# Rotating the PSUM ring of the first feed-forward product and moving one matmul group out of a layer-norm gap, in a fused sequence-mixing and feed-forward layer

## The chip, the cores and the metric

The kernel runs on 8 cores of one Trainium2 chip. Every core works on 2048 tokens of its own and no core waits for another. The metric is the device time of the slowest core, in microseconds (us). Each core has a TensorE (PE in the profile, with its weight loads as PEld), a VectorE (DVE), a ScalarE (ACT), a GpSimd (POOL) and a SyncE (SP); in this kernel the last two mainly issue DMAs.

## The reference

`x` is 2 x 8192 tokens of 1024 features.

```
h   = x @ W_in.T + b_in
s_t = s_(t-1) * decay + B_p * h_t          (a scan over the tokens)
o   = (C_p * s) @ W_out.T + b_out
a   = layernorm(o) * gamma + beta
x1  = layernorm(x + a)
f   = gelu(x1 @ Wq_fc.T + b_fc + 2 * (x1 @ A_fc.T) @ B_fc.T)       (4096 features)
f   = f @ Wq_proj.T + b_proj + 2 * (f @ A_proj.T) @ B_proj.T       (1024 features)
out = layernorm(x1 + f)
```

`Wq` is a weight rounded to 8 bits with one scale per tensor.

## The kernel before, in words

A preparation rounds the two feed-forward weights, folds the low-rank product into them and writes them to DRAM as bf16. Then `emit_mega(r)` (called for r = 0 and 1) handles 1024 tokens as two tiles of 512, numbered 0 and 1. Features lie on the partitions, tokens on the free axis. One product of 128 output features by 512 tokens is a *group*: 8 matmuls of 128x512 (16 in the second feed-forward product) that add up in one PSUM bank. Eight banks exist: `pA`, `pB`, `pW[0]` to `pW[3]` (written as pW0 to pW3 below; the profile calls all four pW), `pst0` and `pbc`.

The stages of one round, in the order in which TensorE meets them:

- `stage_A(n)`: h of tile n (the names end in 0 or 1 for the tile). `sxt` is cast to `sbfA` on ACT, beta is added to `sxt` in place by 8 ACT instructions (`add_beta`), and 8 groups e = 0 to 7 with the weights `swin` go to `pA` (even e) and `pB` (odd e). `stage_A_evac(p, e)` moves a bank to `sut` on ACT. Group e cannot start before group e-2 has left its bank.
- `stage_B(n)`: 8 scans `sstb` on DVE, the first fed by `sut` of e = 0. `stage_y(n)`: one DVE product. `stage_C(n)`: 8 groups with the weights `swout` in pW0 to pW3, moved to `sot` on ACT.
- `stage_D_head` and `stage_D_tail`: the first two layer norms. Both call `ln_stats`.
- `fc_quarter(q)`: 8 groups m = 8q to 8q+7 of the first feed-forward product. `FCRING[m % 4]` names the bank. A gelu on ACT moves it to `sG`. `pj_half`: 8 groups j of 16 matmuls, banks `PJRING[j % 4]` = pW2, pW3, pA, pB, added to `gaf` by ACT (first half) or DVE (second half).
- `ln3_fire(r, sub)`: the last layer norm of a tile, with `ln_stats`, four DVE instructions on `gaf` and two DMAs out.

`ln_stats` runs: a square on ACT and a cast on DVE; 16 matmuls of one column into `pst0`; then a chain on single rows: ACT square, DVE subtract (`pst`), ACT table load, ACT logarithm, ACT exponential (`srow_ab`), DVE product (`srow_ab`). After these it calls `mid_hook`, if there is one, and then the *broadcasts*: a `pbc` matmul pair, ACT copy `sab`, a second `pbc` matmul pair, ACT copy `smub`. What `mid_hook` emits thus stands in each engine's queue between the row chain and the broadcasts.

At the end of round 0 the next round is begun: `load_x(0, ...)`, the load of `swin`, group e = 0 of `stage_A(0)`, and then `ln3_fire(0, 1)` with a hook that holds further work of `stage_A(0)`. Round 1 starts with what is left of it. In round 0 `stage_A(0)` is emitted whole.

The order of work is written out by hand. `Prog.emit` puts each instruction at the end of its engine's list and derives the semaphore waits from the tile names. It also puts a *drain* of the engine ahead of an instruction that reads or writes a tile which the same engine has written since its last drain:

```
if sem_name == e and not is_dma:
    if val > 0:
        need_drain[0] = True
    return
...
if need_drain[0]:
    dirty_hit = any(k in self.dirty[e] for k in reads) or any(
        k in self.dirty[e] for k in writes)
```

On TensorE that is so where a bank comes round again; the drain clears the list of dirty banks. In a ring of four banks one group in four has a drain ahead of it, in `stage_A` one in two.

All of these instructions carry line 132 in the profile, that of the emitter, so rows are told apart by their tiles.

Of the kernel before, what the change touches and what calls it, by code (L numbers as in the profile page):

```python
# [18 lines left out]
NCH = D // 128  # L19
# [145 lines left out]
def build_nc():  # L165
# [25 lines left out]
    es = contextlib.ExitStack()  # L191
    with es:
# [45 lines left out]
        pA = ps("pA", [128, 512])  # L238
        pB = ps("pB", [128, 512])
        pW = [ps(f"pW{i}", [128, 512]) for i in range(4)]  # L240
# [336 lines left out]
        def load_x(n, src_ap):  # L577
            p = n % 2
            P.emit("q", "dma_start", out=sxt2[p][:], in_=src_ap,
                   reads=[f"sxt{p}", f"bfA{p}"], writes=[f"sxt{p}"], sem="xd")  # L580

        def stage_A_evac(p, e):
            pX, pk = (pA, "pA") if e % 2 == 0 else (pB, "pB")
            P.emit("s", "activation", sut2[p][:, e, :], pX[:],
                   AF.Identity, bias=sBb[:, e:e + 1], scale=col(C_BP, e),
                   reads=[pk, "sBb", "sv"], writes=[f"su{p}_{e}"])

        def stage_A(n, add_beta=True, es=None, emit_cast=True,
                    emit_evac=True):
            p = n % 2  # L590
            xk, bk = f"sxt{p}", f"bfA{p}"
            if emit_cast:
                P.emit("s", "activation", sbfA2[p][:], sxt2[p][:],
                       AF.Identity, reads=[xk], writes=[bk])
            if add_beta:
                for c in range(NCH):
                    P.emit("s", "activation", sxt2[p][:, c, :],
                           sxt2[p][:, c, :], AF.Identity,
                           bias=col(C_BET, c),
                           reads=[xk, "sv"], writes=[xk])  # L600
            for e in (range(NCH) if es is None else es):
                pX, pk = (pA, "pA") if e % 2 == 0 else (pB, "pB")
                for k in range(NCH):
                    P.emit("t", "matmul", pX[:],
                           swin[:, k, e * 128:(e + 1) * 128],
                           sbfA2[p][:, k, :],
                           start=(k == 0), stop=(k == NCH - 1),
                           accum=(k > 0), reads=["swin", bk], writes=[pk])
                if emit_evac:
                    stage_A_evac(p, e)  # L610
# [71 lines left out]
                       reads=zkeys[4 * h:4 * h + 4] + ["smub"],  # L682
                       writes=zkeys[4 * h:4 * h + 4])

        FCRING = [(pA, "pA"), (pB, "pB"), (pW[0], "pW0"), (pW[1], "pW1")]
        PJRING = [(pW[2], "pW2"), (pW[3], "pW3"), (pA, "pA"), (pB, "pB")]

        def fc_quarter(q, pieces, jjs=None):
            for jj in (range(8) if jjs is None else jjs):
                m = 8 * q + jj  # L690
                pX, pk = FCRING[m % 4]
                for k in range(NCH):
# [63 lines left out]
        def ln3_fire(r, sub, mid_hook=None):  # L756
            zsl = slice(sub * TT, (sub + 1) * TT)
            zkeys = [f"sz{sub}_{c}" for c in range(NCH)]
            toff = r * 2 * TT + sub * TT
            ln_stats(sz[:, :, zsl], zkeys, gsq, sstk[0:4], gob[:], sstk[4:8],  # L760
                     mid_hook=mid_hook)
            for h in range(2):
                cs = slice(4 * h, 4 * h + 4)
                hb = lambda ap2d: ap2d.rearrange(
                    "p (a n) -> p a n", a=1).broadcast_to([128, 4, TT])
                hk = afk[4 * h:4 * h + 4]
                P.emit("v", "tensor_tensor", gaf[:, cs, :], sz[:, cs, zsl],
                       hb(sab[:]), ALU.mult,
                       reads=zkeys[4 * h:4 * h + 4] + ["sab"], writes=hk)
                P.emit("v", "tensor_tensor", gaf[:, cs, :], gaf[:, cs, :],  # L770
                       hb(smub[:]), ALU.subtract,
                       reads=hk + ["smub"], writes=hk)
                P.emit("g", "dma_start", out=yout_d[:, cs, toff:toff + TT],
                       in_=gaf[:, cs, :], reads=hk,
                       writes=[f"yout{r}{sub}{h}"], sem="out")

        def wload(eng, sem, dst, src, wkeys, hkeys):
            P.emit(eng, "dma_start", out=dst[:], in_=src,
                   reads=wkeys + hkeys, writes=hkeys, sem=sem)

        def emit_mega(r):
# [37 lines left out]
            if r == 0:  # L819
                stage_A(0)  # L820
            else:
                for _e in (1, 2):
                    stage_A_evac(0, _e)
                stage_A(0, emit_cast=False, es=range(3, NCH))
            stage_A(1)
            if r == 0:
                wload(ldg, "wd", swout, wout_d, ["wsc_wo"], ["swout"])
# [31 lines left out]
                emit_evac=False))  # L859
# [23 lines left out]
                emit_evac=False))  # L883
# [12 lines left out]
            if r + 1 < ROUNDS:  # L896
                t1n = (r + 1) * 2 * TT
                load_x(0, xr[:, :, t1n:t1n + TT])
                wload("q", "wd", swin, win_d, ["wsc_wi"], ["swin"])
                stage_A(0, add_beta=False, es=[0], emit_evac=False)  # L900

                def _mh():
                    stage_A(0, add_beta=False, es=[1], emit_cast=False,
                            emit_evac=False)
                    stage_A_evac(0, 0)
                    stage_A(0, add_beta=False, es=[2], emit_cast=False,
                            emit_evac=False)
                ln3_fire(r, 1, mid_hook=_mh)
            else:
                ln3_fire(r, 1)  # L910

# [4 lines left out]
        for r in range(ROUNDS):  # L916
            emit_mega(r)
# [93 lines left out]
```

How the kernel before makes its waits and increments, by code:

```python
        def thunk(eng, wait_list=wait_list, drain=drain, method=method,  # L126
                  args=args, kwargs=kwargs, sem_h=sem_h, d=d):
            for s_h, v in wait_list:
                eng.wait_ge(s_h, v)
            if drain:
                eng.drain()
            ins = getattr(eng, method)(*args, **kwargs)
            ins.then_inc(sem_h, d)
# [8 lines left out]
            def thunk(eng, e=e, snap=snap):  # L142
                for o in snap:
                    if o != e and snap[o] > 0:
                        eng.wait_ge(self.sem[o], snap[o])
                eng.drain()
# [774 lines left out]
        def final_wait(eng, total_out=total_out):  # L921
            eng.wait_ge(P.sem["out"], total_out)
```

## Time and profile before

| what | value |
|---|---|
| median of 2 runs | 1240.2 us (1237.76 and 1242.64) |
| the profiled execution, its own time | 1240.93 us |
| its span on the slowest core (core 1) | 1239.4 us |
| spans of the 8 cores | 1225.6 to 1239.4 us |
| PE, DVE, ACT busy | 770.9, 476.8 and 465.3 us (62%, 38%, 38% of the span) |

The span runs from a core's first to its last instruction; 1.5 us of the execution's time lie around it. A timeline row gives start, duration, engine, operation, output and inputs, count, and in square brackets the idle time of the engine before it and what ended it. Starts are those of the core named. An instruction's end is often later than the next one's start, since both are pipelined; for the pace of TensorE starts are to be compared.

### The profile page before, as it was taken

Reading aid. Unit: us, or ns where it says so; the run is one execution under the profiler, and the core shown is the slowest. Engines: PE = TensorE matmul, PEld = TensorE weight load, DVE = VectorE, ACT = ScalarE, POOL = GpSimd, SP = SyncE. Lnnn points to the kernel's source line nnn. Section 1 sums busy time; section 2 is a strip of 40 time slices with the busy share of each in tenths; the row PEclk is TensorE's granted clock in tenths of the full one; section 3 lists DMA queues with packets and bytes.
Section 4 is the critical chain, followed back from the end, with each engine's and each line's share of the span. In section 5 each row is a group of like instructions: output and inputs, shape, how many; then the busy total and the mean of one; then the engine's idle time right before and its main releaser. Section 6 shows DMA issues by size and latency. Waiting matters only on the chain.

```text
span 1239.4 us, 9392 instructions; the slowest of 8 cores (1225.6 to 1239.4 us)
## 1 busy us (share of the span) xinstructions
PE 770.9 (62%) x3002; PEld 292.5 (24%) x3002; DVE 476.8 (38%) x401; ACT 465.3 (38%) x550; POOL 58.2 (5%) x93
## 2 busy tenths in 40 slices
PE   0010054035327565686999899868568699989992
PEld 0000000010013221232344334323123233433430
DVE  0650069745505607407313020475650622303043
ACT  1011399059715522441431423264244244142402
POOL 0011000012200000000000010000000000000000
PEclk9999999999998877797899999989679789999995
DMA  7953379712352250441270258043043225214101
GB/s 201 336 184 108 131 264 312 240 58 110 115 198 68 91 182 0 136 136 68 68 245 27 69 173 301 1 136 136 1 136 113 91 68 186 86 68 136 68 1 68
DMA packets 50579, 158.49 MB, mean 128 GB/s; under 512 B 2674, under 2 KB 2804, under 8 KB 48468
## 3 DMA queue, kind: packets, MB, share of 16 engines
q1 hardware_dynamic: 26980, 73.85, 17.8%
q0 software_dynamic: 18352, 73.57, 17.4%
q10 hardware_dynamic: 5200, 10.49, 2.7%
q8 instruction: 25, 0.41, 0.1%
q14 instruction: 22, 0.18, 0.0%
HBM read 128.70 MB, written 29.36 MB: 128 GB/s over the span
## 4 chain that ended last, share of the span: by engine, by line
PE 50%; DMA 18%; DVE 11%; ACT 9%; issue 5%; ACTq 4%; DVEq 2%; SPq 0%; POOL 0%; POOLq 0%
PE pW L132 23%; PE pA L132 12%; PE pB L132 11%; DMA wstg<-winT 5%; ACTq L131 4%; DMA wproje<-qbuf 3%; PE pst L132 3%; DMA wstg<-woutT 2%; ACT gsq L132 2%; DVEq L131 2%; DVE sot L132 2%; DVE sstb L132 2%; PE pbc L132 2%; DMA wraw<-wprojT 1%; DVE sxt L132 1%
## 5 line engine op out<-in xcount | busy, mean ns | idle before, releaser
L132 PE MATMUL pW<-sbfA,swout 128*128 128x512 bf16 x256 | 67.5, 427 | 38.6 <-ACT sot L132 24.5
L132 DVE TENSOR_REDUCE samax<-wraw 128x1 f32<-128x1024 f32 (+1 forms) x40 | 74.4, 1859 | 41.8 <-DMA wraw<-wfcT 33.6
L132 DVE TENSOR_TENSOR pst<-pst,srow_ab 1x512 f32<-1x512 f32 x12 | 8.5, 705 | 205.1 <-ACT srow_ab L132 160.2
L132 PE MATMUL pA<-sbfA,swin 128*128 128x512 bf16 x160 | 44.6, 429 | 61.1 <-DMA swin<-wine 36.1
L132 ACT ACTIVATE wraw<-wraw,sscal 128x1024 f32<-128x1024 f32 (+1 forms) x40 | 66.5, 1663 | 33.3 <-DVE sscal L132 33.3
L132 DVE TENSOR_SCALAR qbuf<-wraw 128x1024 bf16<-128x1024 f32 (+1 forms) x40 | 40.6, 1014 | 95.8 <-ACT wraw L132 71.2
L132 DVE TENSOR_TENSOR gaf<-pW,gaf 128x512 f32<-128x512 f32 x16 | 11.1, 691 | 164.4 <-PE pW L132 164.4
L132 PE MATMUL pst<-sid,samax 128*1 128x128 f32 x2 | 0.7, 370 | 113.7 <-DVE samax L132 113.7
L132 ACT ACTIVATE sG<-pW,sbfc,sscal 128x512 bf16<-128x512 f32 x64 | 49.8, 778 | 56.8 <-PE pW L132 55.3
L132 ACT ACTIVATE wstgb<-wstg 128x1024 bf16<-128x1024 f32 x16 | 16.9, 1055 | 118.7 <-DMA wstg<-winT 73.6
L132 PE MATMUL pW<-sscr,s 128*128 128x512 bf16 x256 | 57.9, 379 | 0.0
L132 ACT ACTIVATE sG<-pA,sbfc,sscal 128x512 bf16<-128x512 f32 x32 | 24.9, 777 | 85.6 <-PE pA L132 85.5
L132 PE MATMUL pA<-sbfcTb,safcb 16*128 16x512 bf16 x11 | 6.6, 598 | 74.1 <-ACT abt L132 71.8
L132 DVE TENSOR_TENSOR_SCAN sstb<-sdecay,smcol,sut 128x512 f32<-128x512 f32 x32 | 40.3, 1278 | 28.0 <-ACT sut L132 27.8
L132 ACT CAST abt<-pW 128x512 bf16<-128x512 f32 x84 | 49.0, 583 | 4.5
L132 PE MATMUL pW<-sG,gwout 128*128 128x512 bf16 x128 | 36.5, 437 | 20.1 <-ACT gaf L132 20.1
L132 ACT ACTIVATE sot<-pW,sv 128x512 f32<-128x512 f32 x32 | 22.0, 688 | 71.5 <-PE pW L132 38.9
L132 PE MATMUL pbc<-srow_ab,so1f 1*128 1x512 f32 (+1 forms) x56 | 33.8, 685 | 23.7 <-DVE srow_ab L132 11.7
L132 PE MATMUL pW<-sG,gb 128*128 128x512 bf16 x192 | 43.4, 379 | 4.2 <-ACT sG L132 4.2
L132 PE MATMUL pW<-sG,gx 128*128 128x512 bf16 x192 | 45.9, 382 | 0.0
L132 PEld LDWEIGHTS pW<-sbfA,swout 128*128 128x128 bf16 x256 | 26.7, 108 | 80.4 <-issue 59.0
L132 DVE TENSOR_TENSOR qbuf<-abt,qbuf 128x1024 bf16<-128x1024 bf16 (+1 forms) x40 | 40.5, 1012 | 13.3 <-ACT abt L132 10.1
(133 smaller groups left out, 1335.1 us busy)
## 6 DMA issues: line engine op xcount, KB each, us to landing
wraw<-wfcT SPq DMA_DIRECT2D x4, 4096.0 KB, 37.0
s<-wfce SPq DMA_DIRECT2D x8, 2048.0 KB, 7.9
wraw<-wprojT SPq DMA_DIRECT2D x6, 2048.0 KB, 16.4
gx<-wproje SPq DMA_DIRECT2D x6, 2048.0 KB, 9.4
gb<-wproje POOLq DMA_DIRECT2D x6, 2048.0 KB, 11.2
wfce<-qbuf POOLq DMA_DIRECT2D x8, 1024.0 KB, 8.7
wproje<-qbuf POOLq DMA_DIRECT2D x32, 256.0 KB, 2.3
gwin<-wfce SPq DMA_DIRECT2D x4, 2048.0 KB, 8.2
```

The lines of the kernel that those rows point to most:

```text
L131: eng.drain()
L132: ins = getattr(eng, method)(*args, **kwargs)
```

## The change

Two things change; no arithmetic is added or taken away.

```
-        FCRING = [(pA, "pA"), (pB, "pB"), (pW[0], "pW0"), (pW[1], "pW1")]
+        FCRING = [(pW[0], "pW0"), (pW[1], "pW1"), (pA, "pA"), (pB, "pB")]
...
-                for _e in (1, 2):
+                for _e in (0, 1):
                     stage_A_evac(0, _e)
-                stage_A(0, emit_cast=False, es=range(3, NCH))
+                stage_A(0, emit_cast=False, es=range(2, NCH))
...
                 stage_A(0, add_beta=False, es=[0], emit_evac=False)
-
-                def _mh():
-                    stage_A(0, add_beta=False, es=[1], emit_cast=False,
-                            emit_evac=False)
-                    stage_A_evac(0, 0)
-                    stage_A(0, add_beta=False, es=[2], emit_cast=False,
-                            emit_evac=False)
-                ln3_fire(r, 1, mid_hook=_mh)
+                ln3_fire(r, 1, mid_hook=lambda: stage_A(
+                    0, add_beta=False, es=[1], emit_cast=False,
+                    emit_evac=False))
```

The first edit turns the ring of `fc_quarter` by two places, in all 16 quarters of the two rounds. The second concerns the one seam between round 0 and round 1: group e = 2 and the evacuation of group e = 0 leave the gap in the layer norm and come after it.

TensorE at the seam, from the end of the statistics on (group e = 1 is the first row in both), before:

```order
L132 MATMUL pB<-sbfA0,swin 128x512 x8
L132 MATMUL pA<-sbfA0,swin 128x512 [waits sem_s]
L132 MATMUL pA<-sbfA0,swin 128x512 x7
L132 MATMUL pbc<-srow_ab,so1f 128x512 [waits sem_v]
L132 MATMUL pbc<-srow_ab,so1f 128x512 [waits sem_s]
```

and now:

```order
L132 MATMUL pB<-sbfA0,swin 128x512 x8
L132 MATMUL pbc<-srow_ab,so1f 128x512 [waits sem_v]
L132 MATMUL pbc<-srow_ab,so1f 128x512 [waits sem_s]
L132 MATMUL pA<-sbfA0,swin 128x512 [waits sem_s]
L132 MATMUL pA<-sbfA0,swin 128x512 x7
```

The 8 matmuls of group e = 2 have moved from ahead of the two broadcast products to behind them.

ScalarE at the same place, from the exponential of the row chain to the first evacuations behind the eight beta additions (`sxt0`), before:

```order
L132 ACTIVATE srow_ab<-srow_ab 1x512
L132 ACTIVATE sut0<-pA,sBb,sv 128x512
L132 COPY sab<-pbc 128x512 [waits sem_t]
L132 COPY smub<-pbc 128x512 [waits sem_t]
L132 ACTIVATE sut0<-pB,sBb,sv 128x512
L132 ACTIVATE sut0<-pA,sBb,sv 128x512
L132 ACTIVATE sxt0<-sxt0,sv 128x512 x8
L132 ACTIVATE sut0<-pB,sBb,sv 128x512 [waits sem_t]
L132 ACTIVATE sut0<-pA,sBb,sv 128x512 [waits sem_t]
```

and now:

```order
L132 ACTIVATE srow_ab<-srow_ab 1x512
L132 COPY sab<-pbc 128x512 [waits sem_t]
L132 COPY smub<-pbc 128x512 [waits sem_t]
L132 ACTIVATE sut0<-pA,sBb,sv 128x512
L132 ACTIVATE sut0<-pB,sBb,sv 128x512
L132 ACTIVATE sxt0<-sxt0,sv 128x512 x8
L132 ACTIVATE sut0<-pA,sBb,sv 128x512 [waits sem_t]
L132 ACTIVATE sut0<-pB,sBb,sv 128x512 [waits sem_t]
L132 ACTIVATE sut0<-pA,sBb,sv 128x512 [waits sem_t]
```

The evacuation of e = 0 now stands behind the two copies; ahead of the beta additions stand two evacuations as before (of e = 0 and 1, formerly of 1 and 2), and behind them six (formerly five).

TensorE where `pj_half` (second half, inputs `sG`) is followed by `fc_quarter(0)` (input `sscr`), before:

```order
L132 MATMUL pB<-sG,gb_46 128x512 [waits sem_v]
L132 MATMUL pB<-sG,gb_46 128x512 x7
L132 MATMUL pB<-sG,gx_47 128x512 x8
L132 MATMUL pA<-sscr,s 128x512 [waits sem_wd,sem_s,sem_v]
L132 MATMUL pA<-sscr,s 128x512 x3
```

and now:

```order
L132 MATMUL pB<-sG,gb_46 128x512 [waits sem_v]
L132 MATMUL pB<-sG,gb_46 128x512 x7
L132 MATMUL pB<-sG,gx_47 128x512 x8
L132 MATMUL pW<-sscr,s 128x512 [waits sem_wd,sem_s]
L132 MATMUL pW<-sscr,s 128x512 x3
```

The first group of the quarter no longer waits for DVE (`sem_v`), which empties `pA` of the group before last.

## Rows read from the trace of the kernel before

**Rows 1.** The page, part 4: the chain that ended last, whole span, by engine.
```profile
PE 50%; DMA 18%; DVE 11%; ACT 9%; issue 5%; ACTq 4%; DVEq 2%; SPq 0%; POOL 0%; POOLq 0%
```

**Rows 2.** Spans and mean granted TensorE clock of the two longest cores.
```profile
core 1: 1239.4 us, clock 0.915
core 2: 1239.3 us, clock 0.918
```

**Rows 3.** Chain that ended last, core 1, 807 to 850 us: start, us, what.
```profile
808.60 1.89 PE pA L132 x8
...
849.61 1.90 PE pB L132 x8
```

**Rows 4.** Timeline, core 1, the seam between the rounds.
```profile
807.80 0.68 DVE L132 TENSOR_TENSOR srow_ab<-pst,srow_ab 1x512 f32<-1x512 f32 x1 [2.86 <-ACT srow_ab L132]
808.60 1.89 PE L132 MATMUL pA<-sbfA,swin 128*128 128x512 bf16 x8 [3.32 <-ACT sut L132]
...
811.62 0.59 ACT L132 COPY sab<-pbc 128x512 f32<-128x512 f32 x1 [3.17 <-PE pbc L132]
...
812.43 1.14 PE L132 MATMUL pbc<-srow_ab,so1f 1*128 1x512 f32 x2 [0.89 <-ACT sab L132]
813.65 0.59 ACT L132 COPY smub<-pbc 128x512 f32<-128x512 f32 x1 [1.44 <-PE pbc L132]
...
815.07 3.57 PE L132 MATMUL pB<-sbfA,swin 128*128 128x512 bf16 x8 [1.50 <-ACT sut L132]
815.67 6.35 ACT L132 ACTIVATE sxt<-sxt,sv 128x512 f32<-128x512 f32 x8
...
821.93 0.76 ACT L132 ACTIVATE sut<-pB,sBb,sv 128x512 bf16<-128x512 f32 x1
...
822.90 1.90 PE L132 MATMUL pB<-sbfA,swin 128*128 128x512 bf16 x8 [1.69 <-ACT sut L132]
...
826.63 1.90 PE L132 MATMUL pB<-sbfA,swin 128*128 128x512 bf16 x8
```

**Rows 5.** Timeline, the same place: core 2 (two rows), then group 2 on cores 5 and 0.
```profile
804.58 3.29 PE L132 MATMUL pA<-sbfA,swin 128*128 128x512 bf16 x8 [3.31 <-ACT sut L132]
...
811.02 0.59 ACT L132 COPY smub<-pbc 128x512 f32<-128x512 f32 x1 [1.42 <-PE pbc L132]
...
803.36 3.24 PE L132 MATMUL pA<-sbfA,swin 128*128 128x512 bf16 x8 [3.31 <-ACT sut L132]
...
799.26 3.51 PE L132 MATMUL pA<-sbfA,swin 128*128 128x512 bf16 x8 [3.32 <-ACT sut L132]
```

**Rows 6.** Timeline, core 1, the broadcasts of the last layer norm (no hook there).
```profile
1220.00 2.04 PE L132 MATMUL pbc<-srow_ab,so1f 1*128 1x512 f32 x2 [5.18 <-DVE srow_ab L132]
1222.13 0.59 ACT L132 COPY sab<-pbc 128x512 f32<-128x512 f32 x1 [3.11 <-PE pbc L132]
...
1222.93 2.07 PE L132 MATMUL pbc<-srow_ab,so1f 1*128 1x512 f32 x2 [0.89 <-ACT sab L132]
1225.09 0.59 ACT L132 COPY smub<-pbc 128x512 f32<-128x512 f32 x1 [2.37 <-PE pbc L132]
```

**Rows 7.** Windows, core 1: stretch, length, busy time of PE, PEld, DVE, ACT, POOL, clock, DMA.
```profile
807.00:811.00 4.00, 2.40 (x10) 1.00 (x10) 0.68 (x1) 1.41 (x2) 0.00 (x0) 1.00 0.00 0
815.00:819.00 4.00, 3.94 (x10) 1.46 (x11) 3.91 (x2) 3.59 (x6) 0.77 (x1) 0.50 0.02 8
```

**Rows 8.** Timeline, core 1, TensorE: stage A of tile 1, groups 4 to 6.
```profile
843.88 1.89 PE L132 MATMUL pA<-sbfA,swin 128*128 128x512 bf16 x8
...
845.87 1.90 PE L132 MATMUL pB<-sbfA,swin 128*128 128x512 bf16 x8
...
847.61 1.89 PE L132 MATMUL pA<-sbfA,swin 128*128 128x512 bf16 x8
```

**Rows 9.** Timeline, core 1, TensorE: end of `pj_half`, first group of `fc_quarter(2)`.
```profile
595.05 1.89 PE L132 MATMUL pB<-sG,gx 128*128 128x512 bf16 x8
597.05 1.90 PE L132 MATMUL pA<-sscr,gwin 128*128 128x512 bf16 x8
```

## The prediction

> **What bounds the kernel now.** I read the spans of the cores first. Cores 1 and 2 end together, at 1239.4 and 1239.3 us [rows 2], so the argument has to hold for both. The chain that ended last then shows where an edit can count: half of the span is TensorE and 9% ScalarE, 18% are DMA waits [rows 1], which lie in the preparation and which nothing here touches. Both edits touch TensorE. Two questions remain: does the chain run through the seam between the rounds, and what does TensorE wait for where a quarter of the first feed-forward product begins.
>
> For the seam I read the chain in order of time [rows 3] and then the timeline [rows 4]. The chain goes through group e = 2 at 808.60, the broadcasts and copies, the eight beta additions on ScalarE, the groups left of stage A, the cast for tile 1, and the groups of tile 1 up to 849.61. So every microsecond gained or lost here reaches the end, as far as a wait behind it does not take it back. The reader should see in rows 4 that TensorE stands still for 3.32 us before group 2, until ScalarE has moved group 0 out of `pA`. That evacuation waits for nothing but its place behind the row chain. The gap is filled by the hook only at its end: the DVE row that the first broadcast needs is ready at 807.80 + 0.68 = 808.48, before group 2 has even begun. Group 2 stands in the way of the broadcast.
>
> **Seam: the broadcasts come earlier.** Call T the start of group 2 before. Core 1: T = 808.60, `smub` is copied at 813.65, T + 5.05 [rows 4]. Core 2: T = 804.58, `smub` at 811.02, T + 6.44 [rows 5]. The difference is the clock: on core 1 the 8 matmuls took 1.89 us, on core 2 3.29. Of the eight cores core 1 alone has the short form, the other seven lie between core 5's 3.24 and core 0's 3.51 [rows 5].
>
> Without group 2 the first broadcast product starts as soon as the DVE row is there, about 808.63 on core 1, which is T + 0.03. From a product's start to its copy it is 813.65 - 812.43 = 1.22 us at the full clock [rows 4] and 1225.09 - 1222.93 = 2.16 at the half [rows 6]. From the `sab` copy to the second product it is 812.43 - 811.62 = 0.81. So `smub` would be copied
>
> - at T + 0.03 + 1.22 + 0.81 + 1.22 = T + 3.28 with both products at the full clock,
> - at T + 0.03 + 2.16 + 0.81 + 2.16 = T + 5.16 with both at the half clock.
>
> Against before: core 1 gains 1.77 at best and loses 0.11 at worst; core 2 gains 3.16 at best and 1.28 at worst. Which clock? On core 1 the granted clock is 1.00 (2.4 GHz) from 807 to 811 and 0.50 (1.2 GHz) from 815 to 819 [rows 7]; what TensorE did before it fell were the one-column statistics, one group, the 3.32 us of idle time and little more. On the seven others it was low as soon as T. Group 2's own work was what raised it there again. With that gone, I expect low clocks on the seven, and a mixed case on core 1 (first product full, second half: T + 4.22, a gain of 0.83).
>
> **Seam: group 2 has to be done later.** It now starts when group 0 has been moved behind the `smub` copy. Group 3 did the same before, 815.07 - 813.65 = 1.42 us after the copy, at the low clock, while ScalarE turned to its beta additions, 6.35 us from 815.67 [rows 4]. Now groups 2 and 3 run under this cover. Two low-clock groups end at most 1.42 + 2 x 3.57 = 8.6 us after the copy; the first evacuation behind the additions starts 821.93 - 813.65 = 8.28 after it and needs only the first of the two. The cover is just long enough.
>
> Behind it, before, three groups were left (5, 6, 7): group 5 at 822.90, 9.25 after the copy, group 7 at 826.63, 12.98 after it. Now four are left. Group 4 takes the place of group 5, at 9.25, since it too waits for the first evacuation behind the additions. Group 7 comes three groups later, with one drain: 1.73 + 1.99 + 1.73 = 5.45 (a group costs 847.61 - 845.87 = 1.74 without a drain and 845.87 - 843.88 = 1.99 with one [rows 8]). That makes 14.70 after the copy, 1.72 more than 12.98.
>
> The seam's balance for group 7, and with it for the cast, the beta additions and stage A of tile 1, is the copy's shift plus 1.72: core 1 between -0.05 and +1.83, by the mixed case +0.89; core 2 between -1.44 and +0.44. I take +0.4, which is core 2's low-clock case and lies within core 1's bounds; both ends, -1.4 and +1.8, stay in the range.
>
> What else moves: VectorE's four instructions on `gaf`, and with them the output DMAs and the load of `swout` queued behind these on GpSimd, start earlier by the shift of `sab`. Nobody waits for them at the end (tile 0's scans wait for stage A's evacuations), so I count nothing. The first scan needs `sut` of group 0, now some 5 us later, but still ahead of those four instructions on VectorE, which come first in its queue. No cost.
>
> **The drains.** I followed the emitter's rule through both programs: TensorE has 107 drains before and 105 now. A drain costs 1.99 - 1.74 = 0.25 us where TensorE does not wait anyway [rows 8]. One goes in each round where `pj_half` of tile 0 is followed by group 16 of the first product: from 595.05 to 597.05 it is 2.00 us for what should be 1.74 [rows 9]. Both lie where TensorE is the chain: 2 x 0.26 = -0.5. In stage A of tile 1 of round 1 the drains change places, from groups 3, 5, 7 to 2, 4, 6, and the one at group 2 is spent behind a wait: about -0.2.
>
> **The ring's first bank.** The quarter's first groups no longer need the bank that the group before last filled. Was that a wait? The row at 597.05 carries no idle mark, and all of its 0.26 is the drain. Before, group m = 0 or 16 came a whole 16-matmul group, 3.5 us, after that bank was full, and moving a bank takes ScalarE some 0.76 [rows 4]. So nothing goes but the drain, and what follows is symmetric: the bank distances are 4 groups in both programs, and at the join back to `pj_half`, whose third group takes `pA`, the bank filled by m = 14 or 30 has had two 16-matmul groups to be emptied. I count 0, with bounds of -0.8 (four more joins of 0.2 each) and +0.3.
>
> **Sum.** +0.4 - 0.5 - 0.2 = -0.3 us, on the profiled execution's 1240.93 (span 1239.4 and 1.5 around it): 1240.6. The median of the runs shown is 1240.2, 0.7 below it; from that it makes 1239.9, my prediction. A change of 2% would be 25 us, about what a measurement of this kernel can tell from none; both edits are an order below.
>
> **The clock rule.** Seven of eight cores ran group 2 at the low clock for nearly all of its length, after 3.3 us of idle time [rows 5]. The Trainium skill ("TensorE: Matmul & The Clock Gate", section "Why this matters for your kernels") advises against idle gaps between matmul bursts, because they bring the half rate back, and so speaks against taking the filler out of this gap. By that rule the seam comes out as in the low-clock case on every core and perhaps beyond it; that is the first rival.
>
> **Rivals.**
>
> *Slower: the low clock lasts beyond the cover.* Now nothing but two product pairs of `pbc` keeps TensorE busy between group 1 and group 2. If the clock is still at the half when group 4 starts, that group takes 3.57 us instead of 1.90, 1.67 more, on top of core 1's worst case: +1.8 + 1.7 - 0.7 = +2.8, 1243.0 from the median. It decides from the point where groups 2 and 3 no longer raise it. For it: the row at 815.07 is still wholly slow after a group and four products. Against it: group 5 at 822.90 was at full speed after exactly such two groups, and 6 and 7 too.
>
> *Faster: ScalarE alone is the chain.* The chain of waits lists the beta additions and then evacuations. If groups 4 to 7 kept up with ScalarE, the 1.72 would not be paid and the copy's shift would stay, -1.8 to -3.2, with the drains -2.5 to -3.9: about 1237.0. Against it: the rows after 822.90 show TensorE's groups without idle marks and evacuations that wait for them.
>
> *Faster: the ring frees a real wait.* If each of the 8 joins into the quarters 0 and 2 cost a drain's time, and all went, that would be -2.0 together with the seam's +0.4: 1238.6. The count of drains (two fewer in all) speaks against it. And should the seam edit do nothing at all because waits for other things set the order, 0.5 to 0.7 from the drains would be left, inside my forecast.
>
> **Chances.** The forecast 0.72, its own range -1.9 to +1.5, that is 1238.3 to 1241.7. The slower rival 0.13, ScalarE as the chain 0.09, the ring's wait 0.05, something unseen 0.01. The two runs before lie 2.4 us to either side of their median, more than the whole effect, so the range is mostly theirs: 1237.0 to 1243.0. Faster by over 2% 0.01, within 2% 0.98, slower by over 2% 0.01.
>
> **What would show it.** In the new profile: the first `pbc` pair begins about 0.15 us after the DVE row; the pair takes 2.0 us on most cores, not 1.1; groups 2 and 3 run at the low clock under the beta additions; the step from `smub` to group 7 is 14.7 us instead of 13.0; the step into group 16 in tile 0 is 1.74, not 2.00; the third group after each join carries the drain instead of the first. I would be wrong if group 4 were slow, if an idle mark stood before a group of a quarter, or if the step from T to the last group of tile 1 (41.0 us on core 1) changed by more than 2 us.

## The result, and the profile after

The changed kernel is slower by about a quarter of a per cent: a median of 1246.2 us over 43 runs against 1243.15 for the kernel before over 42 runs on the same chips, ratio 1.0023 (95% interval 1.0015 to 1.0031), +2.9 us. The forecast was -0.3 us, its own range -1.9 to +1.5. It is within 2%, as given 0.98, but the loss lies outside the forecast's own range. 1246.2 also lies above the high end of 1243.0; about 3 us of that are the kernel before, which took 1243.15 here where 1240.2 was shown then. The profiled execution took 1247.54 us.

The page, part 4 (chain that ended last, by engine), after:

```profile
PE 48%; DMA 18%; DVE 12%; ACT 9%; issue 5%; DVEq 4%; ACTq 3%; SPq 0%; POOLq 0%; POOL 0%
```

Spans and mean granted clock, after:

```profile
core 3: 1245.8 us, clock 0.919
...
core 5: 1245.1 us, clock 0.917
```

Against [rows 1, 2] TensorE has less of the chain (48% for 50%), and two cores end near 1245 instead of 1239. The first question is whether the seam did it. The timeline of core 3 there, after:

```profile
808.33 0.68 DVE L132 TENSOR_TENSOR srow_ab<-pst,srow_ab 1x512 f32<-1x512 f32 x1 [2.86 <-ACT srow_ab L132]
809.16 2.04 PE L132 MATMUL pbc<-srow_ab,so1f 1*128 1x512 f32 x2 [3.35 <-DVE srow_ab L132]
...
814.25 0.59 ACT L132 COPY smub<-pbc 128x512 f32<-128x512 f32 x1 [2.37 <-PE pbc L132]
...
815.66 3.17 PE L132 MATMUL pA<-sbfA,swin 128*128 128x512 bf16 x8 [1.50 <-ACT sut L132]
...
818.67 1.89 PE L132 MATMUL pB<-sbfA,swin 128*128 128x512 bf16 x8
...
823.48 1.90 PE L132 MATMUL pA<-sbfA,swin 128*128 128x512 bf16 x8 [2.92 <-ACT sut L132]
...
828.95 1.89 PE L132 MATMUL pB<-sbfA,swin 128*128 128x512 bf16 x8
```

This is the picture that the prediction drew. The first pair starts 0.15 us after the row's end, takes 2.04 (the low clock), `smub` comes 814.25 - 808.33 = 5.92 after the start of the DVE row (predicted: 0.80 + 5.16 = 5.96), and group 7 comes 828.95 - 814.25 = 14.70 after `smub` (predicted 14.7). Group 3 is already at the full clock, so the cover was looser than thought.

The drain that the ring saves in tile 0 is saved too. TensorE of core 4, last rows of `pj_half` and first of group 16, after:

```profile
586.98 1.89 PE L132 MATMUL pB<-sG,gx 128*128 128x512 bf16 x8
588.70 3.62 PE L132 MATMUL pW<-sscr,gwin 128*128 128x512 bf16 x16
```

That is 1.72 us where [rows 9] have 2.00.

So the listed terms came, and the kernel is slower. The loss lies elsewhere, in `ln3_fire(r, 0)`, the last layer norm of tile 0, some 300 us behind the seam in round 1 and some 100 us ahead of it in round 0. It shows when VectorE's instructions of all eight cores are laid side by side. Three steps, each from start to start:

- S1, from the cast `gob<-sz` to the row `pst<-pst,srow_ab` (two quarters of tile 1's first product on TensorE, then the statistics);
- S2, from the row product `srow_ab` to the first `gaf<-sz,sab` (TensorE finishes the hook's groups, then the first broadcast);
- S3, from the fourth `gaf` instruction to the first `gaf<-pW,gaf` of the second half.

On every core they come in one of few combinations (us):

```
            S1     S2     S3      sum
normal     35.7    4.5   51.5    91.7
late       36.0    5.7   51.5    93.2
mixed      35.3    5.2   51.5    92.0
```

(The sum leaves out what lies between S2 and S3 and is the same everywhere.) S3 is longer than 51.5 on some cores (below). The late form does not occur in the profile of before (that of its repeat, e3, has it on two cores in round 0); after has it on four cores in round 0 and on five in round 1. Core 4, round 1, after:

```profile
1095.59 3.60 ACT L132 ACTIVATE gsq<-sz 128x4096 bf16<-128x4096 f32 x1
...
1102.91 3.09 PE L132 MATMUL pW<-sG,gwout 128*128 128x512 bf16 x8
1103.76 0.70 DVE L132 TENSOR_TENSOR pst<-pst,srow_ab 1x512 f32<-1x512 f32 x1 [33.70 <-ACT srow_ab L132]
...
1107.33 0.68 DVE L132 TENSOR_TENSOR srow_ab<-pst,srow_ab 1x512 f32<-1x512 f32 x1 [2.86 <-ACT srow_ab L132]
...
1112.33 0.58 ACT L132 COPY sab<-pbc 128x512 f32<-128x512 f32 x1 [5.15 <-PE pbc L132]
1113.06 2.29 DVE L132 TENSOR_TENSOR gaf<-sz,sab 128x2048 f32<-128x2048 f32 x1 [5.04 <-ACT sab L132]
...
1118.31 0.77 POOL L132 DMA_DIRECT2D youtT<-gaf  x1 [120.38 <-DVE gaf L132]
...
1123.00 1.26 ACT L132 ACTIVATE gaf<-pW,sbpb 128x512 f32<-128x512 f32 x2 [8.08 <-DMA youtT<-gaf]
```

The granted clock of the same core in windows (stretch, length, PE, PEld, DVE, ACT, POOL busy, clock, DMA share, GB/s), after:

```profile
1099.00:1103.00 4.00, 3.59 (x16) 0.98 (x17) 0.00 (x0) 0.19 (x1) 0.00 (x0) 0.50 0.00 0
1103.00:1107.00 4.00, 4.00 (x14) 1.56 (x15) 0.70 (x1) 2.91 (x4) 0.00 (x0) 0.70 0.00 0
...
1115.00:1119.00 4.00, 4.00 (x20) 1.82 (x19) 3.82 (x3) 0.00 (x0) 0.69 (x1) 1.00 0.00 0
```

The statistics ran wholly at the low clock (0.50), and most of the hook's first 8 matmuls did too (3.09 us, where 8 take 1.9 at the full clock). `sab` waited 5.15 us, because the hook's groups stand ahead of the broadcast and so end later. The chain on VectorE from there leads to the output DMA at 1118.31, and ScalarE's `gaf<-pW`, which needs the space that this DMA reads, stands still for 8.08 us. TensorE cannot go on without it.

The normal form is to be seen in the kernel of experiment e2 (the seam edit alone), core 7, round 1:

```profile
1098.99 3.60 ACT L132 ACTIVATE gsq<-sz 128x4096 bf16<-128x4096 f32 x1
1102.81 0.59 PE L132 MATMUL pst<-gsq,socd 128*1 128x512 bf16 x1 [4.32 <-ACT gsq L132]
...
1106.02 1.90 PE L132 MATMUL pW<-sG,gwout 128*128 128x512 bf16 x8
1106.88 0.70 DVE L132 TENSOR_TENSOR pst<-pst,srow_ab 1x512 f32<-1x512 f32 x1 [33.41 <-PE pW L132]
...
1114.25 0.59 ACT L132 COPY sab<-pbc 128x512 f32<-128x512 f32 x1 [3.96 <-PE pbc L132]
...
1116.23 3.41 PE L132 MATMUL pA<-sG,gwout 128*128 128x512 bf16 x8
1120.23 0.77 POOL L132 DMA_DIRECT2D youtT<-gaf  x1 [118.53 <-DVE gaf L132]
1124.94 1.27 ACT L132 ACTIVATE gaf<-pW,sbpb 128x512 f32<-128x512 f32 x2 [7.96 <-DMA youtT<-gaf]
```

Windows of the same core:

```profile
1103.00:1106.00 3.00, 3.00 (x15) 0.77 (x11) 0.00 (x0) 0.00 (x0) 0.00 (x0) 0.56 0.00 0
...
1116.00:1120.00 4.00, 4.00 (x12) 1.48 (x12) 3.82 (x3) 0.59 (x1) 0.00 (x0) 0.59 0.00 0
```

Here too the clock is low for several microseconds, but in two pieces. The second (0.59 from 1116 to 1120, the 8 matmuls that took 3.41) lies behind the broadcasts, and what it delays is ready before ScalarE's 7.96 us of waiting for the output DMA end. It costs nothing. From the square `gsq` to the output DMA it is 1120.23 - 1098.99 = 21.24 us here and 1118.31 - 1095.59 = 22.72 in the late form: 1.5 us. From the DMA's issue to ScalarE's resumption it is 4.7 us in both, so in round 1 these 1.5 us stay. In round 0 most of them come back before round 1: from the cast `gob<-sz` of round 0 to that of round 1 it is 409.7 us on core 0 of after, which has the late form in round 0, and 410.0 on its cores 1, 4, 6 and 7, which do not.

On the longest cores the output DMA also lands later. Core 3 of after and core 2 of before, round 1, from issue to ScalarE's resumption:

```profile
1128.74 0.77 POOL L132 DMA_DIRECT2D youtT<-gaf  x1 [120.83 <-DVE gaf L132]
1135.91 1.27 ACT L132 ACTIVATE gaf<-pW,sbpb 128x512 f32<-128x512 f32 x2 [10.55 <-DMA youtT<-gaf]
```

```profile
1124.71 0.77 POOL L132 DMA_DIRECT2D youtT<-gaf  x1 [121.02 <-DVE gaf L132]
...
1130.62 1.27 ACT L132 ACTIVATE gaf<-pW,sbpb 128x512 f32<-128x512 f32 x2 [9.29 <-DMA youtT<-gaf]
```

7.17 us after, 5.91 before, against 4.69 on core 4 above. In steps, core 3 of after against core 2 of before: in round 0 S1 + S2 41.7 for 40.2 and S3 54.7 for 52.6, the seam +0.2, from there to the last layer norm of tile 0 in round 1 -0.7, its four `gaf` instructions -0.4, S3 56.8 for 54.0: 1.5 + 2.1 + 0.2 - 0.7 - 0.4 + 2.8 = 5.5 us. With 0.9 that core 3 was behind at the first of these steps it makes 6.4 of the 6.5 between the spans of 1239.3 and 1245.8. Single executions differ by more than the medians do, so this says where time lies, not how large the effect is.

One profile below, that of the ring alone, has a lower granted clock on four cores throughout round 1; of it only round 0 is read.

### The profile page after: what moved, and what is told of

It is laid out like the page before. It is cut to its first block, busy times and chain, and to the rows that moved or that the text cites. A ratio compares the mean times of both kernels' runs of the same rounds, so it can differ in the third digit from the quotient of the medians.

```text
span 1245.8 us, 9391 instructions; the slowest of 8 cores (1227.8 to 1245.8 us)
## 1 busy us (share of the span) xinstructions
PE 769.1 (62%) x3002; PEld 292.5 (23%) x3002; DVE 477.2 (38%) x401; ACT 465.3 (37%) x550; POOL 58.0 (5%) x93
## 4 chain that ended last, share of the span: by engine, by line
PE 48%; DMA 18%; DVE 12%; ACT 9%; issue 5%; DVEq 4%; ACTq 3%; SPq 0%; POOLq 0%; POOL 0%
PE pW L132 23%; PE pA L132 11%; PE pB L132 10%; DMA wstg<-winT 5%; DVEq L131 4%; DMA wproje<-qbuf 3%; PE pst L132 3%; ACTq L131 3%; ACT gsq L132 2%; DMA wstg<-woutT 2%; PE pbc L132 2%; DVE sot L132 2%; DVE sstb L132 2%; ACT sxt L132 2%; DVE samax L132 2%
## 5 line engine op out<-in xcount | busy, mean ns | idle before, releaser
L132 PE MATMUL pW<-sscr,s 128*128 128x512 bf16 x256 | 64.1, 406 | 17.6 <-ACT sscr L132 16.9
L132 PE MATMUL pW<-sG,gwout 128*128 128x512 bf16 x128 | 39.3, 462 | 25.1 <-ACT gaf L132 25.1
L132 PE MATMUL pbc<-srow_ab,so1f 1*128 1x512 f32 (+1 forms) x56 | 35.7, 719 | 28.0 <-DVE srow_ab L132 15.6
L132 DVE TENSOR_TENSOR_SCAN sstb<-sdecay,smcol,sut 128x512 f32<-128x512 f32 x32 | 40.6, 1280 | 29.6 <-ACT sut L132 29.3
L132 PE MATMUL pst<-gsq,socd 128*1 128x512 bf16 x96 | 32.3, 497 | 21.5 <-ACT gsq L132 21.1
```

Of the source, the lines that this page charges most:

```text
L132: ins = getattr(eng, method)(*args, **kwargs)
```

## The experiments

Five rounds each; ratios are to the kernel before on the same chip, with 95% intervals.

**e1: the ring edit alone.**

```
-        FCRING = [(pA, "pA"), (pB, "pB"), (pW[0], "pW0"), (pW[1], "pW1")]
+        FCRING = [(pW[0], "pW0"), (pW[1], "pW1"), (pA, "pA"), (pB, "pB")]
```

> The ring edit alone (FCRING starts with pW0, pW1); the seam between the rounds is as before. Theory A, the loss of 2.9 us lies at the seam: this kernel is 0.5 us faster than before (two drains fewer, 0.26 us each), ratio 0.9996. Theory B, the loss lies in the ring, through other times of waits and transfers in the feed-forward part: 2 to 3.5 us slower, ratio 1.002 to 1.003, with rows of the seam as before.

Measured 1242.31 us, ratio 1.0021 (1.0004 to 1.0038): +2.6 us, as theory B has it.

**e2: the seam edit alone** (the diff of the change without its first two lines).

> The seam edit alone (group e = 2 and the evacuation of e = 0 behind the layer norm's broadcasts); the ring is as before. Theory A (loss at the seam or made there): 3 to 3.5 us slower, ratio 1.0025 to 1.003. Theory B (loss in the ring): within 0.5 us of before. In both the step from the row product of the layer norm to the last scan of tile 1 is about 47.6 us, as on seven of the eight cores before, and group 7 starts 14.7 us after the smub copy.

Measured 1235.59 us, 0.9968 (0.9953 to 0.9984): faster by 0.3%, 4.0 us (2.0 to 5.8). Neither theory foresaw a gain. Group 7 starts 14.7 us after the `smub` copy on all eight cores, as expected.

**e3: the kernel before again**, as a control.

> The kernel before, once more, as a control: ratio 1.000 within 0.001. By either theory nothing else. It shows how the spans of the eight cores, and the waits for the output DMA where the second tile's projection starts, vary without any edit: if the two-peaked wait (51.5 us on most cores, 54 to 57 on one or two) comes from the distance in time between two cores and not from the edit, it appears here with the same frequency.

Measured 1239.38 us, 0.9999 (0.9982 to 1.0017). Here S3 reaches 52.5 us at most.

**e4: the changed kernel again.**

> Both edits, once more: ratio 1.0015 to 1.003 if the first measurement holds. Theory A: as e2 within 0.7 us. Theory B: as e1 within 0.7 us. If the two parts add up, the sum of the excesses of e1 and e2.

Measured 1243.03 us, 1.0027 (1.0008 to 1.0047). The two edits don't add up: -0.32% and +0.21% give +0.27%. With the ring edit in, the seam edit's gain is gone. The loss is the ring's, which was to save 0.5 us of drains and cost nothing.

**e5: both edits, with drains forced back** to the three places per round where only the old ring has them.

```
+        if e == "t" and self.force_t:
+            need_drain[0] = True
+            self.force_t = False
```

In `emit_mega`, `P.force_t = True` stands ahead of group 16 of tile 0, of group 0 of tile 1 and of group 16 of tile 1.

> Both edits, and in addition three forced drains a round on TensorE (ahead of groups 16 of tile 0, 0 of tile 1 and 16 of tile 1), so that every drain stands at the same place in the order as in the kernel with the seam edit alone; the banks stay turned. Theory D, the ring costs through where and when TensorE's drains fall (they set how the end of a quarter lies to the clock's falls): about 1235.6 us on the chip of the first four, as the seam edit alone, ratio 0.997 to before. Theory K, it costs through the banks themselves: 1243, ratio 1.002 to 1.003, 0.5 us above both edits.

Measured 1237.85 us, 0.9977 (0.9957 to 0.9997). The new banks with the old drains are as fast as the seam alone, within the intervals. It is theory D: not the banks cost, but the drains that are missing. A kernel with fewer drains is slower.

**e6: both edits, and 14 useless matmuls** ahead of the statistics of tile 0's last layer norm, to keep TensorE's clock up. Their results are overwritten.

```
+            if sub == 0:
+                for i in range(14):
+                    P.emit("t", "matmul", pbc[:], s1[:, i % 8, 0:128],
+                           sscr[:, i % 8, :], start=True, stop=True,
+                           accum=(i > 0), reads=["s1", "sscr0", "sscr1"],
+                           writes=["pbc"])
```

> Both edits, and 14 matmuls without use (128x512 into pbc) in the idle time of TensorE ahead of the statistics of the last layer norm of tile 0, in both rounds (work is added, the output is unchanged). Theory C, the ring costs because these statistics and the broadcasts behind them run at the low clock more often: the steps over them come down from 36.0 + 5.7 us to 35.3 + 4.5 on all cores, and the time by 1.5 to 3.5 us below both edits. Theory O, the ring costs through the wait of the next projection for the output DMA: the time stays within 1 us of both edits.

Measured 1236.71 us, 0.9982 (0.9960 to 1.0005). On all eight cores and in both rounds S1 + S2 is 34.3 + 4.5: no late and no mixed form is left, and the statistics are 1.4 us shorter than in the normal one. But two cores had S3 of 54.3 and 56.7 in round 1, so the DMA's part is not touched by it. Against both edits (1.0023, and 1.0027 in e4) this is about 5 us faster; theory C had 1.5 to 3.5.

**e7: both edits, and tile 0's last layer norm writes in place** (to `sz`), so that `gaf` is free at once and nobody waits for the output DMA.

```
+                dst = sz[:, cs, zsl] if sub == 0 else gaf[:, cs, :]
```

`dst` replaces `gaf[:, cs, :]` in the two products and in the DMA. **e8** has the same with the seam edit alone, and **e11** with the kernel before.

> Both edits, and the last layer norm of tile 0 writes its result into sz instead of gaf, so that the evacuations of the next projection into gaf no longer wait for the output DMA. Theory O (ring's cost is this wait, above all on the later core of a pair): 3 to 6 us below both edits, and equal to e8 within 1 us. Theory C or D: some 1 to 3 us below both edits, by what the wait costs in any version, but still 1.5 to 4 us above e8.

Measured 1231.58 us, 0.9927 (0.9900 to 0.9954), some 12 us below both edits, more than either theory had.

> The seam edit alone with the same redirection of the output. Theory O: equal to e7 within 1 us. Theory C or D: 1.5 to 4 us below e7. Against the seam edit alone it gains what the wait costs there, 0.5 to 3 us.

Measured 1233.14 us, 0.9938 (0.9915 to 0.9961): not below e7, against theories C and D.

> The kernel before, with the result of tile 0 written into sz instead of gaf. If the wait for the output DMA is what turns lost clock into lost time in every version, this one lies with e7 and e8, ratio 0.993 to 0.995, and the step over the next projection is 50.4 or 48.7 us instead of 51.5 to 56.8. If the seam edit has a worth of its own beside the wait, e8 is faster than this by more than 1 us.

Measured 1232.06 us, 0.9929 (0.9902 to 0.9957). With the wait gone, three kernels that spread from 0.9968 to 1.0027 lie within 0.0011 of each other. Each interval is some 0.0027 wide to either side, so no worth of either edit can be told apart any more, but up to 3 us could hide. The gain of the in-place write is not all in S3, which falls by 1.1 us a round on most cores: the seam, from the cast `gob<-sz` to `smcol<-sstb`, is 56.2 us on all cores of e11 against 58.3 on four and 57.6 on three of before. The timeline of e7, core 1, round 1, shows a late form that costs nothing:

```profile
1100.26 3.09 PE L132 MATMUL pW<-sG,gwout 128*128 128x512 bf16 x8
...
1109.67 0.59 ACT L132 COPY sab<-pbc 128x512 f32<-128x512 f32 x1 [5.14 <-PE pbc L132]
...
1111.53 1.90 PE L132 MATMUL pA<-sG,gwout 128*128 128x512 bf16 x8
1112.17 1.27 ACT L132 ACTIVATE gaf<-pW,sbpb 128x512 f32<-128x512 f32 x2
```

`sab` is as late as in the kernel after, but `gaf<-pW` now carries no idle mark and comes 2.5 us after `sab` instead of 10.7, and TensorE's 8 matmuls are at the full clock. Within these three steps the low clock now costs the same, early or late:

```
without the wait      S1     S2     S3      sum
normal               35.7    4.5   50.4    90.6
late                 36.0    5.7   48.7    90.4
mixed                35.3    5.2   50.4    90.9
```

With the wait, what is lost ahead of the output DMA stays lost (93.2), and what is lost behind it is free (91.7).

**e9: both edits and one forced drain a round**, ahead of group 16 in tile 0; **e10: both edits and forced drains ahead of groups 0 and 16 in tile 1 only**. Together they are e5.

> Both edits, with one forced drain a round, ahead of group 16 of tile 0 only: the 0.26 us that the ring saves there are given back, the drains of tile 1 stay where the ring puts them. If what the ring saves in tile 0 is what moves the end of the quarters against the clock, this one is as the seam edit alone (ratio 0.997 to 0.998, step over statistics and broadcasts 35.7 + 4.5 us on most cores). If it is tile 1's drains, it is as both edits (1.002 to 1.003, 36.0 + 5.7 on most cores).

Measured 1237.48 us, 0.9968 (0.9945 to 0.9992).

> Both edits, with two forced drains a round, ahead of groups 0 and 16 of tile 1 only; tile 0 keeps the saving. The mirror of e9: 0.997 to 0.998 if tile 1's drains are the cause, 1.002 to 1.003 if tile 0's saving is, between the two if both take part.

Measured 1244.21 us, 1.0029 (1.0007 to 1.0052). The forms are more mixed than expected (late on two and four cores), the time is that of both edits. TensorE of core 4 at the step into group 16 of tile 0 (the emitter's line is 136 here), in e9:

```profile
590.08 1.89 PE L136 MATMUL pB<-sG,gx 128*128 128x512 bf16 x8
592.08 3.62 PE L136 MATMUL pW<-sscr,gwin 128*128 128x512 bf16 x16
```

and in e10:

```profile
589.72 1.89 PE L136 MATMUL pB<-sG,gx 128*128 128x512 bf16 x8
591.45 3.62 PE L136 MATMUL pW<-sscr,gwin 128*128 128x512 bf16 x16
```

2.00 against 1.73 us, on all cores and in both rounds. e9 differs from both edits (1.0023; e4 1.0027) by this drain alone, and is 0.6% faster. The drains of tile 1, which e10 has and e9 has not, change nothing: e10 is as both edits. So a quarter of a microsecond a round, by which TensorE is held up at this place, makes the kernel faster. It is the drain that the prediction booked as a gain.

How often the forms occur, and the length L from the `pst` row of this layer norm in round 0 to VectorE's last instruction (median of the cores and longest core, one execution each):

```
                      late forms    mixed forms   L, median  L, longest  ratio
                      round 0, 1    round 0, 1
before                 0, 0          1, 4          526.6      531.0
e3 before again        2, 0          2, 2          526.2      527.5      0.9999
e1 ring                4, -          0, -            -          -        1.0021
e2 seam                0, 0          1, 0          525.8      526.9      0.9968
after                  4, 5          0, 3          527.8      536.3      1.0023
e4 after again         6, 3          0, 5          527.7      534.2      1.0027
e10 drains, tile 1     2, 4          3, 4          527.7      532.8      1.0029
e9 drain, tile 0       0, 0          1, 0          526.0      528.5      0.9968
e5 all three drains    0, 1          1, 0          525.9      530.2      0.9977
e6 fillers             0, 0          0, 0          522.6      531.2      0.9982
e7 after, in place     5, 3          1, 5          522.9      523.2      0.9927
e8 seam, in place      2, 0          2, 0          521.3      523.1      0.9938
e11 before, in place   1, 0          0, 0          521.2      521.4      0.9929
e12 (below)            0, 0          0, 0          518.2      518.2      0.9899
```

In round 0 the kernels without the drain in tile 0 (ring, after, e4, e10, e7; e6 has fillers) have the late form on 2 to 6 cores of 8, those with it on none to 2. In round 1, where the 1.5 us stay, the two kinds do not overlap: 3 to 5 cores without the drain (after, e4, e10, e7), none or one with it. And where ScalarE waits for no output DMA, the longest core is at most 1.8 us above the median (e8), where it was up to 8.6 with the wait (e6). In L e7 is still 1.6 us longer than e8 and e11; five of its cores have the mixed form in round 1.

The traces show that the forms are decided earlier. The first statistics behind the dropped drain are those of `stage_D_tail(1)`. Round 1 of before, TensorE's first broadcast pair there and the second group behind the broadcasts, core 4 (normal) and core 2 (mixed):

```profile
1007.64 1.09 PE L132 MATMUL pbc<-srow_ab,so1f 1*128 1x512 f32 x2 [1.63 <-DVE srow_ab L132]
...
1014.73 1.94 PE L132 MATMUL pB<-sscr,gwin 128*128 128x512 bf16 x8
```

```profile
1015.22 1.60 PE L132 MATMUL pbc<-srow_ab,so1f 1*128 1x512 f32 x2 [1.63 <-DVE srow_ab L132]
...
1023.27 3.20 PE L132 MATMUL pB<-sscr,gwin 128*128 128x512 bf16 x8
```

On core 4 one group behind the broadcasts is slow (3.58 us); on core 2 the clock falls in the first pair already and is low over two groups (3.60 and 3.20). In the late form (core 4 of after) it falls in the first pair too (1.44 us), and one slow group follows. Call S0 the step from the first `sz<-sxt,sab` of this layer norm to the first `gaf<-pW,gaf` of tile 0, more than 50 us ahead of the statistics in S1. In all kernels but the two with fillers (e1 in round 0 only), all 35 occurrences of the mixed form have S0 of about 31.3 us; of the 42 late ones 41 have 29.6 to 29.7; of the 107 normal ones 104 have 29.0 to 29.1. So the mixed form costs 2.2 us ahead of its 0.3. The profiles would fit this as the source of the seam edit's gain (mixed in round 1: four cores of before, none of e2), but e3 has the form on two only, and no run tests it.

**e12: what the findings suggest**: the seam edit alone, tile 0's layer norm in place, 14 useless matmuls ahead of its statistics, and 20 ahead of and 18 behind the statistics of the very last layer norm, where TensorE has nothing else to do.

```
+            if sub == 0 or r == 1:
+                for i in range(14 if sub == 0 else 20):
...
+                def _fill():
+                    for i in range(18):
...
+                ln3_fire(r, 1, mid_hook=_fill)
```

The matmuls are those of e6, the 18 with `pA` in place of `pbc`.

> The seam edit alone, the output of tile 0 through sz, 14 matmuls without use ahead of the statistics of the last layer norm of tile 0, and 20 ahead of and 18 behind those of the very last layer norm (work is added, the output is unchanged). If the low clock in the statistics and broadcasts costs its own length: 1.4 us a round less and some 3.5 us less at the end than e8, ratio 0.988 to 0.990. If the clock's fall is only put off to the next stage, only the end's 3.5 us are gained: 0.990 to 0.992.

Measured 1229.3 us, 0.9899 (0.9871 to 0.9927), 11 us less than before and the lowest of all. That is at the border of the two ranges, so the time does not decide between them; S1 is 34.3 us on all cores, and L is 3.1 us shorter than in e8, less than the 1.4 + 3.5 of the first. TensorE of core 5 at the end:

```profile
1197.08 4.48 PE L132 MATMUL pbc<-sscr,s 128*128 128x512 bf16 x20
...
1204.70 4.06 PE L132 MATMUL pA<-sscr,s 128*128 128x512 bf16 x18
...
1209.95 1.09 PE L132 MATMUL pbc<-srow_ab,so1f 1*128 1x512 f32 x2 [1.19 <-DVE srow_ab L132]
...
1211.93 1.11 PE L132 MATMUL pbc<-srow_ab,so1f 1*128 1x512 f32 x2 [0.89 <-ACT sab L132]
```

The two broadcasts take 1.09 and 1.11 us where [rows 6] have 2.04 and 2.07. What the end fillers and the in-place write each bring in this kernel was not tried apart; e8 against e12 is 0.4% with overlapping intervals.

## Why the prediction was wrong

**The path: wrong from the start.** The prediction says that the chain's 18% of DMA waits "lie in the preparation" and that nothing here touches them. Most do. But three of them are waits for the output, two of these for `gaf` behind the last layer norm of tile 0, one a round (start and length in the chain of before, core 1):

```profile
717.67 4.88 DMA youtT<-gaf
...
1127.25 5.06 DMA youtT<-gaf
```

The chain reaches them through the statistics, the hook's groups, the broadcast and VectorE's `gaf`. With this premise the place where the time changed was put aside unread.

**The seam: right at its place, wrong for the kernel.** The copy's shift by the low-clock case, the 14.70 to group 7 and the full clock from group 4 on all came. On cores that had run group 2 slowly, from the cast `gob<-sz` to stage B's `smcol<-sstb` it is 58.3 before and 58.1 after (core 4 of both), or 57.6 (core 2) and 57.8 (core 3), so -0.2 and +0.2. Core 1, with the short form before, had 56.2, against 57.8 to 58.4 after: +1.6 to +2.2. +0.4 was taken, within -1.4 to +1.8. The first rival (low clock beyond the cover) did not happen: group 4 took 1.90. ScalarE as the chain did not happen either: group 7 was paid. But the edit alone made the kernel 4.0 us faster (e2), where its two terms, +0.4 and -0.2, had it 0.2 slower. So the sum of terms failed for this edit too.

**"The drains": this is the step that failed.** It said 2 x 0.26 = -0.5 and counted this as time of the chain. The drain did go, 2.00 became 1.72. But its whole effect was taken to be its own length. The prediction never asked what else stands on TensorE's time between that place and the next wait, and what the earlier start does there. The same drain, given back once a round, takes the kernel from 1.0023 to 1.0029 (after, e4, e10) to 0.9968 (e9): 0.6%, about 7 us of the other sign, some thirteen times the two drains' 0.54. Its route, as far as the traces show it, is the granted clock, first in `stage_D_tail(1)` and then in the statistics of the last layer norm, the hook in front of the broadcast, and ScalarE's wait for the output DMA.

**"The ring's first bank": right in itself.** The banks cost and gain nothing that these runs can tell: e5, which has the new banks and the old drains, gives 0.9977, e2 with the old banks 0.9968, and their intervals overlap. The rival that the ring frees a real wait did not happen.

**Where the idle gap was looked for.** The prediction weighed the half rate after an idle gap at the seam only, where it cost little. The same stands ahead of the statistics in the last layer norm: 4.32 us of idle time for `gsq` in the timeline of e2, and then the low clock in the windows. There the prediction did not look, since no edit touched the place. (The rule cited from the Trainium skill, "TensorE: Matmul & The Clock Gate", section "Why this matters for your kernels", agrees with both places: behind 3.35 us of idle time at the seam the pair took 2.04 us, behind 4.32 us here the granted clock was 0.56.)

**The rivals** lacked the one that happened: a change of a quarter microsecond ahead moves the low clock from behind the output DMA's issue to ahead of it. What spoke for it was in the trace of before: four cores in round 1 had another combination of S1 and S2 than the rest, with the same instructions. That cores running one program fall into different, discrete step lengths is the sign that such a point is near. **The range** leaned on the scatter of the medians and left no room for a shift of form, worth +1.5 us in round 1, more on the longest core.

**What stays open.** Why 0.27 us less at group 16 shifts the clock's fall and return in `stage_D_tail(1)`, and why S0 goes with the form of S1 and S2 more than 50 us later, was not found; only that they do so in almost every case. The late form also occurs with the drain in place (e3, e8, e11, e5), so the drain changes how often it comes and is not its only source. How the 7 us between e9 and both edits divide into forms and longer waits on the longest core is not shown either: the median of L differs by 1.7 to 1.8 us only. And why the output DMA lands in 7.2 us instead of 4.7 on the longest cores is not shown, since the cores' profiles cannot be laid on one time axis. That the wait for it carries most of this into the span is what e7, e8 and e11 show: without it the kernels are within 0.0011.

## What to carry to other kernels

Look for places where an engine waits for a DMA out of a buffer that it wants to write again: in this kernel time lost ahead of the last such DMA's issue stayed lost (1.5 us in round 1), and time lost behind it was free, so that a shift of 0.27 us upstream cost many times its own size. Take the wait away first (here by writing in place, which brought three kernels from between 0.997 and 1.003 down to between 0.993 and 0.994), and judge small edits after that. When a chain is read by shares, look at where each DMA wait in it stands, before the waits are put aside as a whole. And before a drain or an idle instant on TensorE is booked at its length, compare the same step on all cores and both rounds: lengths that fell into two or three values were the sign here that the granted clock decides, and the sum of terms was then not the forecast.

## What the runs showed of the hardware that was not expected

TensorE's clock can be held by work that serves nothing. With 14 matmuls of 128x512 (3.18 us) ahead of them, the one-column statistics and what stands ahead of them are 1.4 us shorter (S1 34.3 for 35.7), on all cores, and the matmuls cost nothing, since TensorE waits for `gsq` there. Where such work was missing, on core 4 of after, TensorE had stood idle for `gsq`, and the granted clock was 0.50 from 1099 to 1103, all through these one-column matmuls.

VectorE has a pause of 0.44 us that the profile puts down to no semaphore and that moves with the program. In every kernel with the seam edit it stands ahead of the cast `gob<-sxt`; core 4, after:

```profile
888.82 4.42 DVE L132 TENSOR_TENSOR gsq<-sxt 128x4096 bf16<-128x4096 f32 x1
893.69 2.29 DVE L132 CAST gob<-sxt 128x4096 bf16<-128x4096 f32 x1 [0.44 <-issue]
```

and core 4 before:

```profile
887.18 4.42 DVE L132 TENSOR_TENSOR gsq<-sxt 128x4096 bf16<-128x4096 f32 x1
891.70 2.29 DVE L132 CAST gob<-sxt 128x4096 bf16<-128x4096 f32 x1
```

4.87 us for 4.52. Before, it stands in round 1 ahead of the fourth `gaf` instruction of the last layer norm of tile 0, and there it is on the path: from the first of them to the first `gaf<-pW,gaf` it is 58.9 to 59.0 us on before's four normal cores and 58.6 on five of e2's. What it is was not tried.
